# Where a decoder layer's value projection stands in the order of work: one bank beside each of eight units, or two banks at a time

**Profile.** One profiled execution on the slowest core, in us unless ns is written; L12 is line 12 of the kernel. 1 busy time (PEld: TensorE's weight loads), 2 busy tenths in 40 slices (PEclk: granted clock), 3 DMA queues, 4 the chain that ended last, 5 costly groups with the idle time before them and its releaser, 6 DMA issues.

```text
span 2720.9 us, 55638 instructions
## 1 busy us (share of the span) xinstructions
PE 2546.9 (94%) x20402; PEld 2052.3 (75%) x20402; DVE 2206.4 (81%) x6495; ACT 1928.3 (71%) x5180; POOL 1493.3 (55%) x1576
## 2 busy tenths in 40 slices
PE   5678989999999999999999999999999999999975
PEld 3557767877877877887787787787787787787754
DVE  3767888888888888888888888888888888888873
ACT  3346767777777777777777777877877777776752
POOL 4334555565565665555665565665556565564442
PEclk7789999999999999999999999999999999999987
DMA  3000000000000000000000000000000000000000
GB/s 105 16 1 17 9 14 13 1 29 14 1 27 1 2 28 14 2 26 1 1 33 10 2 26 2 1 33 10 2 26 1 10 25 17 10 2 5 1 5 8
DMA packets 20463, 37.36 MB, mean 14 GB/s; under 512 B 2208, under 2 KB 9248, under 8 KB 20064
## 3 DMA queue, kind: packets, MB, share of 16 engines
q1 hardware_dynamic: 20192, 33.79, 3.9%
HBM read 32.74 MB, written 1.05 MB: 12 GB/s over the span
## 4 chain that ended last, share of the span: by engine, by line
PE 61%; DVE 29%; POOL 5%; ACT 2%; issue 2%; DMA 0%; SPq 0%; POOLq 0%; DVEq 0%
PE ps L891 8%; PE ps L860 8%; PE ps L872 8%; DVE work L1454 8%; DVE lnbuf L1371 6%; PE ps L765 5%; PE ps L619 5%; PE ps L621 4%; PE ps L620 4%; PE ps L905 4%; PE ps L755 4%; PE ps L938 3%; PE ps L929 3%; DVE qk_lo L1433 2%; DVE C_lo L1279 2%; POOL work L1641 2%
## 5 line engine op out<-in xcount | busy, mean ns | idle before, releaser
L1641 POOL TENSOR_TENSOR work<-work,rden 128x512 f32<-128x512 f32 x768 | 783.3, 1042 | 318.9 <-DVE rden L1460 318.7
L1145 ACT ACTIVATE work<-work,nmx 128x256 f32<-128x256 f32 x1536 | 761.8, 500 | 141.5 <-DVE nmx L1454 141.0
L1454 DVE CUSTOM_DVE_ANT_0 work<-ps,maskb,rowscale 128x256 f32<-128x256 f32 x1536 | 634.9, 479 | 59.3 <-PE ps L860 58.4
L1577 POOL TENSOR_TENSOR cwork<-cwork,cmx 128x1024 f32<-128x1024 f32 x94 | 179.0, 1904 | 426.1 <-DVE cmx L1311 426.1
L872 PE MATMUL ps<-ident,work 128*128 128x128 f32 x3072 | 404.9, 276 | 1.1 <-POOL work L1641 1.0
L872 PEld LDWEIGHTS ps<-ident,work 128*128 128x128 f32 x3072 | 344.0, 141 | 78.1 <-issue 63.4
L891 PE MATMUL ps<-pt,V 128*64 128x256 f32 x3072 | 374.5, 386 | 2.5 <-DVE Vp L1293 1.6
L1582 POOL TENSOR_TENSOR cwork<-cwork,crec 128x1024 f32<-128x1024 f32 x106 | 202.0, 1906 | 220.2 <-DVE crec L1325 220.2
L1131 ACT CAST qk_hi<-ps 128x512 fp32r<-128x512 f32 x384 | 220.0, 590 | 143.9 <-PE ps L621 131.5
L1464 DVE COPY pt<-ps 128x512 f32<-128x512 f32 x384 | 257.6, 676 | 76.0 <-PE ps L872 69.9
L1145 ACT ACTIVATION_READ_ACCUMULATOR work<-work,nmx 128x1 f32 x1536 | 291.1, 190 | 0.0
(11 more groups left out here) (212 smaller groups left out, 5208.4 us busy)
## 6 DMA issues: line engine op xcount, KB each, us to landing
wo<-in_wo SPq DMA_DIRECT2D x12, 256.0 KB, 2.7
stage<-in_cqT SPq DMA_DIRECT2D x6, 512.0 KB, 3.3
stage<-in_co SPq DMA_DIRECT2D x6, 512.0 KB, 3.4
w<-in_w SPq DMA_DIRECT2D x12, 256.0 KB, 2.9
stage<-in_wv SPq DMA_DIRECT2D x5, 512.0 KB, 5.2
stage<-in_wq SPq DMA_DIRECT2D x10, 256.0 KB, 3.7
stage<-in_wk SPq DMA_DIRECT2D x10, 256.0 KB, 3.4
wo<-in_mask SPq DMA_DIRECT2D x8, 256.0 KB, 2.7
```

The lines of the kernel that those rows point to most:

```text
L1145: e = act.activation(P4[:, a, h, :], P4[:, a, h, :], ACT.Exp, bias=nmx[:, x, c:c + 1], scale=-1.0, accum_out=den[:, x, c:c + 1])
L1454: k = dve.tensor_tensor_reduce(P4[:, a, h, :], ps[:, 256 * a:256 * a + 256], maskb[:, n, :], rowscale[:, n:n + 1], BIG, ALU.add, ALU.min, ...
L1641: pool.tensor_tensor(P4[:, a, :, :], P4[:, a, :, :], r, ALU.mult).then_inc(up("pool_nm", l, u, a), 1)
```

**Old kernel.**

| | before |
|---|---|
| median of 3 runs | 2725.8 us (2720.23 to 2726.27) |
| profiled execution | 2723.24 us, span 2720.9 us |
| TensorE (PE) busy | 2546.9 us, 94% |
| VectorE (DVE) busy | 2206.4 us, 81% |
| ScalarE (ACT) busy | 1928.3 us, 71% |
| GpSimd (POOL) busy | 1493.3 us, 55% |
| chain that ended last | PE 61%, DVE 29%, POOL 5% |
| granted TensorE clock | 0.972 |

**Reference program.**

```python
def _mha(s, t, kv_w, q_w, o_w, o_b, mask):
    kv = s @ kv_w
    k, v = jnp.split(kv, 2, axis=-1)
    q = t @ q_w
    k, v, q = (_heads(k), _heads(v), _heads(q))
    scores = jnp.einsum('bhqd,bhkd->bhqk', q, k) * D ** (-0.5)
    scores = jnp.where(mask[:, None] == 0, jnp.float32(-1000000000.0), scores)
    attn = jax.nn.softmax(scores, axis=-1)
    o = jnp.einsum('bhqk,bhkd->bhqd', attn, v)
    o = o.transpose(0, 2, 1, 3).reshape(t.shape[0], t.shape[1], H * D)
    return o @ o_w + o_b

def step(t, p):                                   # six layers
    tn = _ln(t, norm_g, norm_b)
    t = _mha(tn, tn, skv, sq, sow, sob, tgt_mask) + t      # self attention
    tn = _ln(t, norm_g, norm_b)
    t = _mha(src, tn, ckv, cq, cow, cob, src_mask) + t     # cross attention, 64 context rows
    tn = _ln(t, pg, pb)
    t = t + (jax.nn.relu(tn @ w1 + b1) @ w2 + b2)
    return (t, None)
```

**Change tried.** The eight banks of values are added at other places of the plan. Before, the second half of a slot came with units 3, 4, 5 and 6, and the first half of the next slot with units 11 to 14, one bank each, by turns at the end and in the middle of a pass. Now two banks come at a time, at the ends of the passes of units 5, 7, 13 and 15, right behind `qk`, `ql` and `qe`. The number of instructions, their shapes and the engine of each stay as they were.

```diff
@@ -370,10 +370,12 @@
             back.start(cross(*where(k - 16)[:2], 6 if slot < NLAYER * NG else 2))
         if k >= total:
             return
-        if 3 <= s < 3 + 4:
-            v(slot, 1, s - 3)
-        if 11 <= s < 11 + 4 and slot + 1 < NLAYER * NG:
-            v(slot + 1, 0, s - 11)
+        if s in (5, 7):
+            v(slot, 1, s - 5)
+            v(slot, 1, s - 4)
+        if s in (13, 15) and slot + 1 < NLAYER * NG:
+            v(slot + 1, 0, s - 13)
+            v(slot + 1, 0, s - 12)
         if g == NG - 1 and l + 1 < NLAYER:
             if s == 0:
                 add("ld_self", l + 1, 0)
```

**Estimate beforehand.** TensorE was taken to bound the kernel nearly everywhere, VectorE once or twice per slot; the copies' gain (at most 31 us) was nearly cancelled by returning matmuls, leaving 10 us from filling: 2716 us, range 2690 to 2744.

**Outcome.** The edit hardly moved the run time (+0.15%).

| | before | after |
|---|---|---|
| median | 2723.86 us (20 runs) | 2727.75 us (20 runs) |
| ratio | | 1.0015, 95% interval 1.0008 to 1.0022 |
| profiled execution, span | 2720.9 us | 2726.7 us |
| VectorE busy | 2206.4 us | 2181.8 us |
| TensorE (scores) waiting for VectorE's low parts, 400 to 2400 us | 3.5 us | 21.5 us |

The account below looks back on a forecast made before the run.

Parts of the forecast that it names:

- The filling: Where scores wait until the low parts end, two value banks run in TensorE's 1.16 us gap: 0.4 us per slot, 10 us less.
- Two VectorE copies taken off the chain: Copies ahead of layer norm scalings (0.60 and 0.68 us) move behind the low parts: 1.28 us per slot, at most 31 us.
- TensorE's matmuls leave the stretches: Two banks per half are pushed behind VectorE's limited stretch, one from ahead of it: about 0.77 us comes back each time.
- The sum itself: Over 24 slots, returning matmuls nearly cancel the gain from the copies, leaving the filling's 10 us less.
- The counter-case: Uneven passes, no mid-pass filler, copy delaying softmax 0.68 us in four passes per slot: half is 33 us, 2758 us; slower 0.22.

**Why the prediction was wrong.**

A kernel 10 us faster was forecast (2716 us), and 4 us slower came (2727.75 against 2723.86). The main cause of the outcome is the rotation of PSUM banks. The pair of value banks behind unit 13 (`s` is 13) stands between queries and keys and the scores of unit 14. With one more bank between them than before, the seven banks in turn have gone round, so the scores get the two banks that queries and keys have just filled, and wait until VectorE has made the second low part (`qk_lo`, what rounding left of queries and keys, which empties their bank). TensorE waits 0.63 us there, once per slot in the slots that do not open a layer; from the end of the layer norm's scaling to the product with the values it takes 3.77 us instead of 3.17. With only this half of the change the kernel was 8 us slower (2732.85 against 2724.82, ratio 1.0032, 1.002 to 1.0045).

With the same late places and the pair behind unit 15 kept, but the pair behind unit 13 taken apart so that the scores' four banks are again emptied by a transpose's copy, the two low parts and a copy of ScalarE's, the distance is 3.17 us again and the ratio 0.999 (0.9981 to 0.9999). A neighbour that differs from it only by the exchange of two value banks, so that the fourth bank hangs on VectorE's copy, lost 0.52 us per slot and took 2731.21 us against 2722.43 (ratio 1.0029, 1.002 to 1.0038). No run changed the hand-out of the banks alone with the order of work kept; that it is the bank rests on the replay of the rotation, on the releaser that the traces name at each of these waits, and on these neighbours.

Point by point:

- The filling, which made up the whole forecast: two banks of values fill a gap of 1.16 us in which the scores wait for the low parts, 0.4 us per slot, 10 us in all. This is the step that failed. It was read from one place, behind unit 7, and misread there: 0.99 of the 1.16 us was TensorE waiting for VectorE's copy to `Vp` (values of the cross attention), and only 0.17 us the scores waiting for a low part, as the timeline before has it:

```profile
1352.79 1.13 PE L732 MATMUL ps<-H,ctx_u 64*128 64x512 f32 x4 [0.99 <-DVE Vp L1293]
...
1354.80 0.38 PE L860 MATMUL ps<-qk_hi 64*128 64x256 f32 x2 [0.17 <-DVE qk_lo L1433]
```

  The fill did halve TensorE's idle time in that stretch (1.16 to 0.58 us), but with the first half of the change alone a slot was only 0.05 us shorter (ratio 0.9992, 0.9983 to 1.0001). The pass of units 2 and 3, which gave up a bank of 0.77 us, became only 0.43 us shorter; why not more was not tried. Behind unit 13 the prediction did not look for what the same move does. There the scores did not wait for a low part by more than 0.1 us before, and the fill itself made the wait of 0.63 us, because the scores wait for a bank and the two banks of values move them to a younger one. In place of 0.4 us less per slot the change gave 0.54 us more.
- Two VectorE copies taken off the chain, 1.28 us per slot: wrong too, though the forecast had this gain nearly cancelled. Both copies were on the chain, and yet the one ahead of the scaling behind unit 12 (0.60 us) won nothing, because the scaling's end is set by GpSimd: it ends 0.33 us behind GpSimd's normalizing instructions, having taken 3.20 us with the copy in front of it and 3.79 without. With that copy alone moved to ScalarE the kernel took 2724.09 us against 2724.82 (ratio 0.9998, 0.999 to 1.0007), where this step would have had it 14 us faster. The other copy, ahead of the scaling behind unit 6, was not moved alone. There the scaling did shorten, from 3.63 to 2.07 us, but the chain passed to ScalarE: the exponentials of a unit (four, each with the read of its sum), some copies, its high parts of queries and keys, then VectorE's low parts, then the scores.

The chain that set the end of the kernel after, ahead of the scores of unit 8:

```profile
1555.60 1.98 ACT work L1147 x8
...
1558.68 0.59 ACT pt L1153
1559.27 0.50 ACT qk_hi L1133
1559.77 0.02 issue
1559.79 1.30 DVE qk_lo L1435 x2
1561.09 0.14 issue
1561.23 1.70 PE ps L862 x24
```

- TensorE's matmuls leave the stretches in which VectorE is the limit, and 0.77 us comes back each time: right in its direction. It was shown for one bank only, and at another distance: inside TensorE's wait for the scaling the bank was free, and put behind the scores it cost 0.89 us.
- The sum itself: 1.28 us less and twice 0.77 us back make 0.26 us more per slot, 6 us over 24 slots, and not nothing. With the 10 us of the filling the prediction's own terms give some 3 us faster, not 10.
- The counter-case, uneven passes and VectorE's copy in front of the softmax, up to 33 us: neither showed. With the pairs behind units 5 and 7 alone the passes are as uneven there, and a slot was 0.05 us shorter. The kernel with the ratio 0.999 keeps the pair behind unit 15, with VectorE's copy right in front of the softmax, and a slot costs 0.01 us less than before.
- Size: the range of 2690 to 2744 us held the time, but by its width and not by the reasoning. The sum of slots 4 to 21 in the profiles is 6.3 us longer, which is thirteen times 0.54 us less five times the 0.13 us by which a slot that opens a layer became shorter. The rest of the run, where the granted clock is not full (0.79 before and 0.80 after in the first 200 us), scatters by some us between single profiles and was not taken apart. In the slots that open a layer the rotation hands out the same banks, but the scores of unit 14 start 1.18 us behind the transposes of the scaled rows both before and after, without a wait. In one of them after the change TensorE starts the queries and keys 2.04 us behind the start of VectorE's scaling (in a slot that does not open a layer, 0.16 us ahead of it), and the low parts are done at 1101.32 us, before the scores at 1102.02. By this reading the younger bank costs only where VectorE is the later of the two. No experiment tried this, and why these slots became 0.13 us shorter stays open.

On the scaling that is held by GpSimd: the Trainium skill, SBUF — State Buffer, section Who interferes with whom, says that VectorE and GpSimd share one pair of SBUF ports as an exclusive lock, that `tensor_scalar` can take it in its two-port mode, and that the loser is blocked for the whole instruction. No run here shows which port is held. The blocking the traces do show: behind unit 12 each scaling instruction that starts beside a GpSimd instruction ends 0.08 us behind it, whether that takes 1.54 us or 1.08 us.

**What to carry to other kernels.**

Where buffers go round in turn, moving work changes who waits for whom even if no data dependence changes: before moving a bank, replay the rotation and write beside every taker what must have emptied its bank, for all the banks of a group and not for the first alone, and see which of these stands at the end of a busy engine's queue. Work that stands in front of a wait is free as long as the wait is longer than the work; taking it from there wins nothing, and it costs its length elsewhere (0.89 us here). A new wait costs only what it does not take over from an old one, so compare the idle time of the whole stretch and not one line of the waits. An operation taken from the chain is worth its length only if what follows was not held by another engine as well, so look whether the next instruction's duration grows by what its start gains.

**What the runs showed of the hardware.**

The four scaling instructions of a layer norm (128x128, float32, SBUF to SBUF) take 0.34 us each when GpSimd computes nothing, and a median of 1.08 us, up to 1.54, beside GpSimd's multiplications of 1.9 and 1.0 us each. The same line of the kernel after, in two places of one slot (durations in ns, minimum, median, maximum):

```profile
L1373 DVE TENSOR_SCALAR lnbuf<-t,mv x4: 338/340/347, 1545.8 to 1546.6; 128x128 f32<-128x128 f32 x4
L1373 DVE TENSOR_SCALAR lnbuf<-t,mv x4: 334/1076/1539, 1595.4 to 1598.8; 128x128 f32<-128x128 f32 x4
```

In the second group the first three (1.54, 1.08 and 1.08 us) each start during a GpSimd multiplication and end 0.08 us behind it; the fourth, beside nothing, takes 0.33 us, and so the group ends 0.33 us behind GpSimd's last. The durations on GpSimd are rough in a profile, but its two multiplications of 1.04 us also start 1.00 us apart. So the end of such a group can be a matter of GpSimd's queue alone, and the profile does not say so: it shows a longer busy time of VectorE and no wait.
